# Identity products on TensorE in the waits of three attention openings

**Profiler page.** How to read it: one execution, slowest core, us unless ns; L and a number is a source line. 1 busy time by engine, 2 the same in 40 slices (tenths; PEclk the granted TensorE clock), 3 DMA queues, 4 the chain that set the end, 5 groups by cost and what they waited for, 6 DMA issues and landing times. The chain is left out here.

```text
span 2511.0 us, 47167 instructions
## 1 busy us (share of the span) xinstructions
PE 2243.9 (89%) x16750; PEld 1771.8 (71%) x16756; DVE 1583.0 (63%) x2666; ACT 1188.0 (47%) x2268; POOL 1032.3 (41%) x718
## 2 busy tenths in 40 slices
PE   4799999999996899978997899999999998788766
PEld 2677777777774778866776688888888876566644
DVE  5367787788776433325432588788887884466663
ACT  2355656565652332322213566676676664223242
POOL 4168988898883000000100254554455461111320
PEclk8799999999997899978998999999999999899989
DMA  3000000001000321103403100000000001111200
GB/s 113 21 7 28 28 28 2 28 28 49 2 2 1 98 64 54 54 14 75 94 5 111 44 18 11 28 27 10 20 27 18 10 1 67 56 40 45 89 1 17
DMA packets 104312, 89.86 MB, mean 36 GB/s; under 512 B 33040, under 2 KB 82464, under 8 KB 104112
## 3 DMA queue, kind: packets, MB, share of 16 engines
q1 hardware_dynamic: 103824, 87.21, 11.4%
q0 software_dynamic: 288, 0.00, 0.0%
HBM read 86.15 MB, written 1.05 MB: 35 GB/s over the span
## 5 line engine op out<-in xcount | busy, mean ns | idle before, releaser
L2317 POOL TENSOR_TENSOR xT<-xT,x1b_ring 128x512 f32<-128x512 f32 (+1 forms) x176 | 249.7, 1418 | 213.2 <-ACT x1b_ring L2447 206.3
L953 POOL TENSOR_TENSOR x0b_krstd<-x0b_krstd,minus_half 128x24 f32<-128x24 f32 x64 | 267.5, 4180 | 88.4 <-DVE x0b_krstd L1016 84.7
L973 POOL TENSOR_TENSOR xT<-xT,x0b_ring 128x512 f32<-128x512 f32 (+1 forms) x170 | 239.8, 1411 | 40.2 <-ACT x0b_ring L1190 25.4
L111 DVE TENSOR_TENSOR x1b_plo<-x1b_ring,x1b_phi 128x512 fp32r<-128x512 f32 (+1 forms) x208 | 218.6, 1051 | 6.4 <-issue 4.9
L2462 ACT ACTIVATE x1b_ring<-x_ps,x1b_keymask 128x512 f32<-128x512 f32 (+1 forms) x208 | 143.1, 688 | 131.4 <-DVE xT L2389 126.0
L1190 ACT ACTIVATE x0b_ring<-x0b_ring 128x512 f32<-128x512 f32 (+1 forms) x208 | 131.2, 631 | 151.0 <-DVE x0b_ring L1034 142.6
L1066 DVE TENSOR_TENSOR x0b_ring<-x_ps,x0b_krstd 128x512 f32<-128x512 f32 (+1 forms) x208 | 142.7, 686 | 75.2 <-PE x_ps L858 74.1
L116 PE MATMUL x_ps<-x1b_qy,x1b_yT 128*128 128x512 f32 (+1 forms) x416 | 175.9, 423 | 4.3 <-ACT x1b_ring L2462 2.9
L116 PE MATMUL x_ps<-x1b_phi,x1b_yv 128*128 128x512 f32 (+1 forms) x416 | 166.5, 400 | 1.5 <-ACT x1b_out_sb L2429 1.5
L2389 DVE SCALAR_TENSOR_TENSOR xT<-x_ps,x1b_keymask,xT 128x512 f32<-128x512 f32 (+1 forms) x176 | 131.1, 745 | 57.0 <-PE x_ps L118 56.1
L118 PE MATMUL x_ps<-x1b_qy,x1b_yT 128*128 128x512 f32 (+1 forms) x416 | 164.5, 395 | 0.0
(11 more groups left out here) (594 smaller groups left out, 5688.3 us busy)
## 6 DMA issues: line engine op xcount, KB each, us to landing
x_y<-in_ctx_dram SPq DMA_DIRECT2D x8, 1536.0 KB
x_y<-in_ctx_dram SPq DMA_DIRECT2D x24, 512.0 KB, 3.8
a_wn<-in_L_attn_W_Q_dram SPq DMA_DIRECT2D x16, 256.0 KB, 3.1
a_wn<-in_L_attn_W_K_dram SPq DMA_DIRECT2D x16, 256.0 KB, 3.5
a_wn<-in_L_attn_W_V_dram SPq DMA_DIRECT2D x16, 256.0 KB, 4.1
a_won<-in_L_attn_W_O_dram SPq DMA_DIRECT2D x16, 256.0 KB, 2.9
x1a_wq<-in_L_xattn_Wq_dram SPq DMA_DIRECT2D x4, 1024.0 KB, 10.5
x1c_wo<-in_L_xattn_Wo_dram SPq DMA_DIRECT2D x8, 512.0 KB, 7.0
```

Of the source, the lines that this page charges most:

```text
L111: return v.tensor_tensor(lo, exact, hi.bitcast(F32), ALU.subtract)
L953: ins = g_.tensor_tensor(r, r, c.minus_half[:, 0:8].unsqueeze(1).broadcast_to([P, whole, 8]), ALU.pow)
L973: g_.tensor_tensor(total[half][0:m, :], old, src, ALU.add).then_inc(summed, 1)
L2317: g_.tensor_tensor(total[half][0:m, :], old, src, ALU.add).then_inc(summed, 1)
```

**Timings so far.**

| what | value |
|---|---|
| time, median of 3 runs | 2511.26 us (2510.54 to 2515.74) |
| the profiled execution | 2512.77 us, span 2511.0 us |
| PE busy | 2243.9 us (89%) |
| DVE busy | 1583.0 us (63%) |
| ACT busy | 1188.0 us (47%) |
| POOL busy | 1032.3 us (41%) |
| mean granted clock of TensorE | 0.944 |

**Task.**

```python
def _layernorm(x, axis=-1, eps=1e-05):
    m = jnp.mean(x, axis=axis, keepdims=True)
    v = jnp.var(x, axis=axis, keepdims=True)
    return (x - m) / jnp.sqrt(v + eps)
...
    x = x + _L0_xattn_ref(_layernorm(x, axis=-1), ctx_1024, ...)
    x = x + _L0_attn_ref(_layernorm(x, axis=-1), L0_attn_W_Q, ...)      # 16 heads of 128
    x = x + _L0_ffn_ref(_layernorm(x, axis=-1), ...)
    x = x + _L1_xattn_ref(_layernorm(x, axis=-1), ctx_1024, ...)        # q = x @ Wq: 512 -> 2048
    x = x + _L1_attn_ref(_layernorm(x, axis=-1), L1_attn_w_qkv, ...)    # 32 heads of 64, 4 of keys
    x = x + _L1_ffn_ref(_layernorm(x, axis=-1), ...)
```

**Patch.** A helper, `products`, multiplies the 128 x 128 identity by itself, in f32, into a bank whose content is not read before it is written again. `pass_statistics` does two such products behind each of the four statistics and one behind each of the first two steps of GpSimd; it stands ahead of the transposes of both self attentions. `pass_low_parts` replaces the wait for all four tiles by four waits, with two products behind each of the first three; it stands in both self attentions twice, and in the second cross attention once. There, six more products follow the first high part of the query weights.

```diff
+    def products(self, pe, bank, n):
+
+        for _ in range(n):
+            pe.matmul(self.ps[:, bank, 0:P], self.c.ident[:, :], self.c.ident[:, :], start=True, stop=True)
+
+    def pass_statistics(self, pe):
+        for t in range(T):
+            pe.wait_ge(self.stats_done, t + 1)
+            self.products(pe, self.banks[0], 2)
+        for t in range(2):
+            pe.wait_ge(self.rstd_done, t + 1)
+            self.products(pe, self.banks[0], 1)
+
+    def pass_low_parts(self, pe, done, bank):
+        for t in range(T):
+            pe.wait_ge(done, t + 1)
+            if t < T - 1:
+                self.products(pe, bank, 2)
@@ -1348,9 +1367,10 @@
                 pe.sem_inc(sm.probs_flipped, 2)
                 pe.sem_inc(sm.masked, 2)
+                ln.pass_statistics(pe)
                 ln.tensor(pe)
-                pe.wait_ge(ln.xT_done, T)
-                pe.wait_ge(x_done, T)
+                ln.pass_low_parts(pe, ln.xT_done, 2)
+                ln.pass_low_parts(pe, x_done, 2)
                 pe.wait_ge(zeroed, 1)
@@ -2054,7 +2074,10 @@
                 ln.tensor(pe)
-                pe.wait_ge(x_done, T)
+                ln.pass_low_parts(pe, x_done, 6)
+
+                pe.wait_ge(w_hi, 1)
+                ln.products(pe, 6, 6)
                 for h in range(H1):
```

**Predicted.** TensorE at half clock was taken as the limit behind the three idle openings. Savings of 3, 1.7 and 2.5 us, in all 7, less 1 for later waits, gave 2505.3 us, range 2501.5 to 2510.5.

**Outcome.** The kernel needs nearly the same time, 0.28% less.

Nineteen runs of each kernel give 2507.92 us with the change (2500.91 to 2515.23) and 2514.62 us before (2510.54 to 2520.58): 6.7 us less, a ratio of 0.9972 with a 95% interval of 0.9964 to 0.9981. The runs of one kernel spread over 10 to 14 us, so a single trace is not a measure of the whole.

A forecast was written before the change was run, and what follows sets the result against it.

The forecast's parts named there:

- The mechanism: At three openings, idle TensorE drops to half clock (granted 0.50 to 0.53); unread products in existing waits were to prevent that.
- The sum: Over all three openings: 7 us saved, with 1 us taken off for gains swallowed by later waits.
- the three terms: Savings at the openings: 3 us in self attention 0, 1.7 in the second cross attention, 2.5 in self attention 1.
- The deduction of 1 us for later waits: Over the whole kernel: 1 us taken off the 7 us, for gains that waits further on swallow.
- Self attention 0, forecast -3 us: Up to the first projection: zeroing products and 16 transposes at full clock save half of 5.3 us, plus a little of the flips.
- Second cross attention, forecast -1.7 us: First query tile: 12 products take 2.7 us at full clock against 5.1; some 1.7 of the 2.4 us gained.
- The allowance for products that come too late: Second cross attention: products behind the third row tile come after the clock could fall, so 1.7 of 2.4 us counted.
- Self attention 1, forecast -2.5 us: Its opening: -3.5 us from work no longer at half clock, less about 1 us as eight 0.4 us products delay the flips.
- The other side, 2515 us: All three openings: small products fail to hold the clock and delay flips and queries by 1 to 1.5 us each.

**Why the prediction was right, and where its steps were off.**

The mechanism was right. In the three openings TensorE used to stand idle for 3.8 to 7 us while other engines prepared the rows, and its granted clock then fell to 0.50, the 1.2 GHz level. The work behind the idle time, which sets the end of the stage there, ran at half speed: 16 weight transposes of self attention 0 took 3.62 us and take 1.91 now. The measured cause of the gain is this clock. With all products left out and the split waits kept, the kernel took 2515.84 us against 2515.32 before (ratio 1.0006, 0.9997 to 1.0016), and the granted clock behind the first opening was 0.50 again. With the products it is 1.00, and the kernel takes 2507.92 us against 2514.62 (0.9972, 0.9964 to 0.9981).

The Trainium skill says in "TensorE: Matmul & The Clock Gate", section "Part 1: The HAM clock gate", that "the default state is throttled, and activity releases the throttle". The traces agree: 0.50 behind the idle stretches before, 1.00 in the work behind the products.

The sum was right in size, in part by luck: the three terms missed by 0.8, 0.7 and 0.5 us, and the misses partly cancel. Forecast were 7 us at the openings, less 1 us that later waits would swallow. An opening is counted here from the start of the stage's first statistics to ScalarE's first copy of a projection. In the first trace of each kernel the openings together went from 63.9 to 57.3 us, that is 6.6 us, and the medians differ by 6.7 us. That these two agree so closely is luck as well: the interval of the whole kernel's gain is 4.8 to 9.1 us, and a trace with the split waits and no products had 62.4 us of openings, only 5.1 more than the change. The forecast of 2505.3 us was counted from 2511.3; the kernel before came out at 2514.6 over more runs, so the times lie higher by as much. The deduction of 1 us for later waits had no row behind it, and it can be neither confirmed nor refuted, as the stretches behind the openings scatter by several us from trace to trace.

Term by term:

- **Self attention 0, forecast -3 us, measured -2.2.** The weights' transposes did end 3.1 us earlier, counted from the first statistics (13.2 us against 16.3). But the first projection then waited 0.71 us for VectorE to finish a low part, which half-speed transposes had hidden. The term was mis-sized since it took TensorE as the only limit in that stretch.
- **Second cross attention, forecast -1.7 us, measured -2.4.** The clock did fall, as forecast, but it was back before the first query tile began, so the whole tile ran at 1.00. The allowance for products that come too late was not needed. It was not needed even without the last six: with those alone left out the opening took 21.8 us, as with them, against 24.3 before.
- **Self attention 1, forecast -2.5 us, measured -2.0 between the first two traces.** The early products run at half clock there and hold the flips, the transposes of the state, back: the first flip came 5.1 us after the first statistics and not 3.2, the last one 1.5 us later than before, where I had said about 1. I had counted eight products of 0.4 us ahead of the flips; the change has ten there, with the two behind GpSimd's steps, and they took 4.64 us. That is 0.46 us each, as a transpose at half clock takes 0.23 us (3.62 us over 16) and not the 0.21 I gave. This term is the least certain, as it depends on when the clock falls. Without any product the opening took 20.5 us in one trace and 18.7 in another. With all of them it took 18.5 us in two traces, where the clock fell ahead of the products, and 17.4 in a third, where it fell during them and was back for the flips; the third kernel lacked only six products of the earlier cross attention. Without the early products it took 17.2 us.
- **The other side, 2515 us, needed products too small to hold or bring back the clock.** They were enough in all three openings: self attention 0 ran at 1.00 throughout, and in the other two the clock came back ahead of the work that counts.

Which products matter was not forecast. With only those behind the statistics in the self attentions the kernel took 2512.38 us against 2515.32 (0.9990, 0.9980 to 0.9999); with those left out and the others kept, 2503.49 against 2515.32 (0.9947, 0.9930 to 0.9964). So the products just ahead of the work that counts carry most of the gain: without the early ones the three openings took 56.7 us together, as little as with all products, and with the early ones alone 63.2, against 63.9 before. A smaller gain by the early ones alone isn't excluded, as the first of these intervals reaches to 5 us.

**What to carry to other kernels.**

Where TensorE waits a few microseconds for other engines and then sets the pace, read the granted clock behind the wait: at 0.50, products that nobody reads, put into that wait, give back up to half of the work's time until the clock would have come back by itself. Put them into the last wait ahead of that work. Earlier ones held a clock here that the next wait, 3.79 us long, lost again, and where the clock was already down, ten of them took 4.64 us, outlasted the wait and held real work back. Size the gain by what the next engine can keep up with, and judge it by the length of the opening in several traces, as the whole kernel's runs here spread by more than the gain.

**What the runs showed that I had not expected.**

The clock also dips in places that the change doesn't touch, and not at the same ones in each run. The work behind the opening of self attention 0 took 271.5 us in one trace of the changed kernel, with the clock low for 17 us of it, and 274.9 in another, with 24 us; that behind the opening of self attention 1 took 234.3 us with 31 low and 228.8 with 18. The openings repeated within 0.2 us in these two traces, but that of self attention 1 took 17.4 us and not 18.5 in a third trace with the same instructions there. The Trainium skill, in "TensorE: Matmul & The Clock Gate", section "Part 1: The HAM clock gate", says that the point of the transition depends on how a kernel's start falls against a monitor that runs freely. That fits the scatter; no run here set that position on purpose, so it stays open how much of the scatter is due to it.

The clock can also rise while TensorE is idle. With the last six products ahead of the query tile left out, the ones before them ended, the clock came back about 0.6 us later within a wait of 2.18 us, and the tile ran at 1.00. With only the products behind the statistics, the clock fell within the 3.79 idle us behind the flips of self attention 0 and was at 0.51 over the work that followed.
